# A fused decoder layer on Trainium2: the stacks of the first attention by way of DRAM in another order, and the second input's projections ahead

## What was changed

Every part of Q and K is written to DRAM as soon as it exists, and so often as the stack holds it (3, 2 and 1 copies; the source is broadcast), at the places of the stack. The weights' rows are reordered on the host, so that the features lie dimension by dimension and a stack is one plain array of 96 rows of 8 KB; one transfer reads it. ScalarE's next high part waits until the writes from before have landed. The second input's XT is requested in step 0 between K's parts, its projections run on TensorE ahead of step 1's row scores (VectorE's side of them too), and VectorE makes the constant rows of K1 and pick3 after the first low parts. The load of later XTs moves ahead of the read of the K stack.

```diff
--- before.py
+++ after.py
@@ -39,7 +39,7 @@
 NEG = -1.0e30
 
 
-Q1_PARTS, K1_PARTS = (0, 0, 1, 1, 0, 2), (0, 1, 0, 1, 2, 0)
+STACK_ROWS = (((0, 3, 1), (3, 5, 1), (5, 6, 1)), ((1, 6, 2), (2, 5, 2), (0, 1, 1)))
 MROW = 96
 
@@ -88,7 +88,7 @@
             return ctx.enter_context(nc.semaphore(name))
 
 
-        parts1_dram = nc.dram_tensor("parts1_dram", [6, D, S], BF16, kind="Internal").ap()
+        stacks1_dram = nc.dram_tensor("stacks1_dram", [2, 6, D, S], BF16, kind="Internal").ap()
 
 
         W1 = sb("W1", [P, 2, 3 * D])
@@ -237,6 +237,10 @@
 
             return not fixed(t) or 0 <= t - LAG[stage] < NB
 
+        def early(t):
+
+            return fixed(t) and t == 1
+
         def wait(eng, s, n):
 
@@ -318,16 +322,25 @@
 
                     return n if fixed(n) else sp.snap(n)
 
-                def bounce_out(scratch, parts, i, wrote):
-
-                    sp.dma_start(scratch[3 * i:3 * i + 3].rearrange("s (m p) t -> p s m t", p=P),
-                                 parts[:, i, :, :, :]).then_inc(wrote, 16)
-
-                def stack(dst, scratch, which, width, landed):
-
-                    for r, part in enumerate(which):
-                        sp.dma_start(dst[width * r:width * r + width, :, :], scratch[part].rearrange(
-                            "(h d) t -> d h t", d=width)).then_inc(landed, 16)
+                def bounce_out(i, part, ready, n, wrote):
+
+                    first, end, step = STACK_ROWS[i][part]
+                    copies = len(range(first, end, step))
+                    sp.wait_ge(ready, n)
+                    sp.dma_start(stacks1_dram[i, first:end:step].rearrange("s (p m) t -> p s (m t)", p=P),
+                                 parts1[:, i, part:part + 1, :, :].rearrange("p s m t -> p s (m t)")
+                                 .broadcast_to([P, copies, 2 * S])).then_inc(wrote, 16)
+
+                def stack(dst, i, wrote):
+
+                    sp.wait_ge(wrote, count(48 * p + 48))
+                    sp.dma_start(dst[0:MROW].rearrange("p h t -> p (h t)"), stacks1_dram[i].rearrange(
+                        "s (d h) t -> (s d) (h t)", d=D1)).then_inc(stacks1_in, 16)
+
+                def next_input():
+
+                    sp.wait_ge(proj1, count(3 * p + 3))
+                    sp.dma_start(XT[:], xT[:, :, bass.ds(count(p * S + S), S)]).then_inc(xT_in, 16)
 
                 if on("A", t):
                     wait(sp, v2_ready, count(a))
@@ -338,21 +351,24 @@
 
 
 
-                    wait(sp, stacks1_in, count(192 * p))
-                    sp.wait_ge(low1, count(2 * p + 1))
-                    bounce_out(parts1_dram, parts1, 0, q_out1)
-                    sp.wait_ge(q_out1, count(16 * p + 16))
-                    stack(Q1[:, odd], parts1_dram, Q1_PARTS, D1, stacks1_in)
-                    sp.wait_ge(low1, count(2 * p + 2))
-                    bounce_out(parts1_dram, parts1, 1, k_out1)
-                    sp.wait_ge(k_out1, count(16 * p + 16))
-                    stack(K1[:, odd], parts1_dram, [3 + x for x in K1_PARTS], D1, stacks1_in)
+                    wait(sp, stacks1_in, count(32 * p))
+                    bounce_out(0, 0, high1, count(2 * p + 1), q_out1)
+                    bounce_out(0, 1, mid1, count(2 * p + 1), q_out1)
+                    bounce_out(0, 2, low1, count(2 * p + 1), q_out1)
+                    if not fixed(t) or t > 0:
+                        stack(Q1[:, odd], 0, q_out1)
+                    bounce_out(1, 0, high1, count(2 * p + 2), k_out1)
+                    if fixed(t) and t == 0:
+                        next_input()
+                    bounce_out(1, 1, mid1, count(2 * p + 2), k_out1)
+                    bounce_out(1, 2, low1, count(2 * p + 2), k_out1)
+                    if fixed(t) and t == 0:
+                        stack(Q1[:, odd], 0, q_out1)
+                    elif not fixed(t) or t + 1 < NB:
+                        next_input()
+                    stack(K1[:, odd], 1, k_out1)
                 if fixed(t) and t == 0:
                     load_weights3()
-
-                if not fixed(t) or t + 1 < NB:
-                    sp.wait_ge(proj1, count(3 * p + 3))
-                    sp.dma_start(XT[:], xT[:, :, bass.ds(count(p * S + S), S)]).then_inc(xT_in, 16)
                 if on("C", t):
                     sp.wait_ge(out_ready, count(2 * c + 2))
...
@@ -462,6 +478,7 @@
             def high_part(t, i, fill):
 
                 act.wait_ge(proj1, 3 * t + 1 + i)
+                wait(act, (q_out1, k_out1)[i], 48 * t)
                 nc.scalar.activation(parts1[:, i, 0, :, :].rearrange("p m t -> p (m t)"), bank_of(fill),
                                      ACT.Copy).then_inc(high1, 1)
@@ -557,14 +574,15 @@
             def prepare_constants():
 
                 nc.vector.tensor_copy(identb[:], ident).then_inc(const_ready, 1)
+                for n, blocks in MASKS.items():
+                    for i, block_mask in enumerate(blocks):
+                        nc.vector.tensor_copy(masks[n][:, i * P:i * P + P], cst(block_mask)).then_inc(const_ready, 1)
+                dve.wait_ge(low1, 2)
                 for i in range(2):
                     nc.vector.tensor_copy(K1[MROW:P, i, :, :], cst("pick1", MROW, P).unsqueeze(2).broadcast_to([32, H1, S]))\
                         .then_inc(const_ready, 1)
                 nc.vector.tensor_copy(pick3[:], cst("pick3").unsqueeze(2).broadcast_to([P, H3, P]))\
                     .then_inc(const_ready, 1)
-                for n, blocks in MASKS.items():
-                    for i, block_mask in enumerate(blocks):
-                        nc.vector.tensor_copy(masks[n][:, i * P:i * P + P], cst(block_mask)).then_inc(const_ready, 1)
 
             def norm_stats(i, y, s):
@@ -697,6 +715,8 @@
                 if fixed(t) and t == 1:
                     dve.wait_ge(pool_ready, 8)
                     prepare_constants()
+                    rest1_of(t, 0, "Pq")
+                    rest1_of(t, 1, "Pk")
                 a, b, c1, c = (t - LAG[x] for x in ("A", "B", "C1", "C"))
                 for j in range(N_SC1):
                     if on("A", t) and j < 4:
@@ -713,7 +733,7 @@
                         norm_moments(0, ln1, N_LN1 * b + 2)
                 if on("A", t):
                     split_max(nmax1, nmaxp1, H1, max1, N_SC1 * a + N_SC1, msplit1, 2 * a)
-                if on("P", t):
+                if on("P", t) and not early(t):
                     rest1_of(t, 0, "Pq")
                 if on("C", t):
...
                     copy_max3(c)
-                if on("P", t):
+                if on("P", t) and not early(t):
                     rest1_of(t, 1, "Pk")
...
@@ -842,7 +862,7 @@
                 a = t - LAG["A"]
                 bank = row_ps[:, j % 2, :]
                 if j == 0:
-                    pe.wait_ge(stacks1_in, 192 * a + 192)
+                    pe.wait_ge(stacks1_in, 32 * a + 32)
                 if j >= 2:
                     pe.wait_ge(max1, N_SC1 * a + j - 1)
                 else:
@@ -1080,23 +1100,27 @@
 
             def run(t, odd):
                 b = t - LAG["B"]
-                wait_weights(pe, t)
-                if fixed(t) and t == 1:
+                q1, k1, v1 = Q1[:, 1 - odd], K1[:, 1 - odd], V1[:, 1 - odd]
+
+                def Pq(i, first=False):
+                    if on("P", t) and early(t) == first:
+                        project(t, "Pq", xT_in, 16 * t + 16, W1[:, :, 0:D], XT, i, proj1)
+
+                def Pk(i, first=False):
+                    if on("P", t) and early(t) == first:
+                        project(t, "Pk", xT_in, 16 * t + 16, W1[:, :, D:2 * D], XT, i, proj1)
+
+                def Pv(i, first=False):
+                    if on("P", t) and early(t) == first:
+                        P_v(t, i)
+
+                if early(t):
+                    for projection in (Pq, Pk, Pv):
+                        for i in range(4):
+                            projection(i, first=True)
                     pe.wait_ge(const_ready, 10)
                     pe.wait_ge(pool_ready, 8)
-                q1, k1, v1 = Q1[:, 1 - odd], K1[:, 1 - odd], V1[:, 1 - odd]
-
-                def Pq(i):
-                    if on("P", t):
-                        project(t, "Pq", xT_in, 16 * t + 16, W1[:, :, 0:D], XT, i, proj1)
-
-                def Pk(i):
-                    if on("P", t):
-                        project(t, "Pk", xT_in, 16 * t + 16, W1[:, :, D:2 * D], XT, i, proj1)
-
-                def Pv(i):
-                    if on("P", t):
-                        P_v(t, i)
+                wait_weights(pe, t)
 
                 def K2_(i):
                     if on("B", t):
@@ -1235,10 +1259,13 @@
         return np.stack([v.reshape(2, P) for v in vs]).transpose(2, 0, 1)
 
     w_out = g["L0_attn_w_out"].T.reshape(2, 2, 4, D1, D).transpose(0, 2, 1, 3, 4).reshape(D, D)
+    qkv = g["L0_attn_w_qkv"].reshape(3, D, D)
```

(4 more changed lines are left out.)

## What the kernel has to compute

```python
qkv = x @ w_qkv.T
q, k, v = jnp.split(qkv, 3, axis=-1)
q, k, v = (heads(q), heads(k), heads(v))
o = _windowed_global_attention(q, k, v)     # window 128, global prefix 16
o = o.transpose(0, 2, 1, 3).reshape(Bb, S_, Dm)
...
x = _layernorm(x + _L0_attn_ref(x, L0_attn_w_qkv, L0_attn_w_out), axis=-1)
x = _layernorm(x + _L0_xattn_ref(x, ctx_1024, ctx_1024, L0_xattn_wq_w, L0_xattn_wq_b, L0_xattn_wk_w, L0_xattn_wk_b, L0_xattn_wv_w, L0_xattn_wv_b, 1), axis=-1)
x = _layernorm(x + _L0_ffn_ref(x, L0_ffn_router_prob, L0_ffn_norm_w, L0_ffn_norm_b, L0_ffn_q_w, L0_ffn_q_b, L0_ffn_k_w, L0_ffn_k_b, L0_ffn_v_w, L0_ffn_v_b, L0_ffn_o_w, L0_ffn_o_b), axis=-1)
```

## The kernel as it stood

| what | value |
|---|---|
| median of 3 runs | 752.87 us (750.25 to 757.09) |
| the profiled execution's own time | 753.63 us, span 751.9 us |
| busy: TensorE, VectorE, ScalarE, GpSimd | 667.4 (89%), 487.9, 349.4, 254.9 us |
| chain that ended last | TensorE 75%, VectorE 12%, issue 6%, DMA 2% |
| parts written to DRAM | 32 transfers of 384 KB, 4.0 us to landing each |
| Q and K stacks read | 96 transfers of 128 KB each, 4.8 and 4.6 us to landing |
| XT (an input, transposed) read | 16 transfers of 256 KB, 5.8 us to landing |
| second step: Q and K products from 41.62 us on; V products from 45.10 us on | 3.33 us; 1.99 us |
| second step: K stack's six reads issued, which the third step needs | at 58.76 us |
| third step: its first four K2 products, at 68.52 us | 1.86 us |
| steady step: K stack's six reads issued; row scores of the next step | 174.38 us; from 188.3 us |

### Its profile

How to read it: one execution, slowest core, us unless ns; L and a number is a source line. 1 busy time by engine, 2 the same in 40 slices (tenths; PEclk the granted TensorE clock), 3 DMA queues, 4 the chain that set the end, 5 groups by cost and what they waited for, 6 DMA issues and landing times.

```text
span 751.9 us, 18018 instructions
## 1 busy us (share of the span) xinstructions
PE 667.4 (89%) x6177; PEld 493.8 (66%) x6192; DVE 487.9 (65%) x1802; ACT 349.4 (46%) x753; POOL 254.9 (34%) x444
## 2 busy tenths in 40 slices
PE   3285799999999999999999999999999999989664
PEld 3153577777776777677776777677777776657453
DVE  4254557686866687676867676777778586754432
ACT  2041444546363636445463646355554636354221
POOL 4040243434252433334342524324343425233010
PEclk9598999999999999999999999999999999999675
DMA  6945645437291826355372918264554627100000
GB/s 177 193 64 77 109 62 97 87 75 96 64 121 43 120 61 103 53 94 88 75 93 63 119 42 123 43 109 62 102 80 80 91 67 104 43 2 16 1 15 14
DMA packets 94510, 58.82 MB, mean 78 GB/s; under 512 B 5296, under 2 KB 89968, under 8 KB 94448
## 3 DMA queue, kind: packets, MB, share of 16 engines
q1 hardware_dynamic: 94448, 58.09, 45.1%
HBM read 41.30 MB, written 16.78 MB: 77 GB/s over the span
## 4 chain that ended last, share of the span: by engine, by line
PE 75%; DVE 12%; issue 6%; DMA 2%; ACT 2%; SPq 1%; POOL 1%; DVEq 0%; ACTq 0%; POOLq 0%
PE misc L792 10%; PE acc L792 7%; PE misc L798 7%; PE acc L992 6%; DVE rsum L689 4%; PE acc L1045 4%; PE misc L1068 4%; PE row_ps L859 4%; PE row_ps L792 3%; PE col_ps L965 3%; PE row_ps L875 2%; PE col_ps L1017 2%; DVE XN L760 2%; PE misc L924 2%; PE row_ps L854 2%
## 5 line engine op out<-in xcount | busy, mean ns | idle before, releaser
L392 POOL TENSOR_TENSOR parts<-rest,parts 128x512 bf16<-128x512 f32 x32 | 44.2, 1382 | 177.7 <-ACT parts L446 177.7
L656 DVE CUSTOM_DVE_ANT_0 unused<-row_ps,CST 128x256 f32<-128x256 f32 x256 | 92.5, 420 | 7.6 <-issue 7.2
L399 POOL TENSOR_TENSOR rstd<-vare,minus_half 128x2 f32<-128x2 f32 (+1 forms) x48 | 38.9, 810 | 160.7 <-DVE nmean L583 107.8
L384 POOL TENSOR_SCALAR_AFFINE_SELECT PT<-PT 128x512 f32<-128x512 f32 x128 | 82.1, 641 | 0.0
L689 DVE RECIPROCAL rsum<-acc 128x128 f32<-128x128 f32 (+1 forms) x64 | 36.9, 615 | 62.3 <-PE acc L992 62.3
L530 ACT ACTIVATE PT<-col_ps 128x512 f32<-128x512 f32 x128 | 69.3, 596 | 15.7 <-PE col_ps L1019 15.0
L792 PE MATMUL acc<-XT,W 128*128 128x256 f32 x256 | 71.4, 397 | 5.3 <-DMA XT<-in_xT 5.3
L646 DVE TENSOR_REDUCE nmax<-row_ps 128x4 f32<-128x512 f32 x64 | 43.4, 678 | 42.9 <-PE row_ps L854 31.9
L792 PEld LDWEIGHTS acc<-XT,W 128*128 128x128 f32 x256 | 47.0, 198 | 15.0 <-DMA W<-in_w_qkvT 5.3
L859 PE MATMUL row_ps<-K,Q 96*128 96x256 bf16 x256 | 49.6, 276 | 1.3 <-DVE nmax L656 0.9
L1017 PE MATMUL col_ps<-Q,K 128*128 128x256 bf16 x256 | 47.4, 277 | 3.0 <-DVE Q L641 0.7
(11 more groups left out here) (147 smaller groups left out, 1750.0 us busy)
## 6 DMA issues: line engine op xcount, KB each, us to landing
parts_dram<-parts SPq DMA_DIRECT2D x32, 384.0 KB, 4.0
Q<-parts_dram SPq DMA_DIRECT2D x96, 128.0 KB, 4.8
K<-parts_dram SPq DMA_DIRECT2D x96, 128.0 KB, 4.6
XT<-in_xT SPq DMA_DIRECT2D x16, 256.0 KB, 5.8
XR<-in_x SPq DMA_DIRECT2D x16, 256.0 KB, 2.8
CT<-in_ctxT SPq DMA_DIRECT2D x16, 256.0 KB, 3.3
out<-OUT SPq DMA_DIRECT2D x16, 256.0 KB, 3.1
W<-in_w_qkvT SPq DMA_DIRECT2D x1, 512.0 KB, 3.7
```

Source lines behind the costliest of these rows:

```text
L384: nc.gpsimd.affine_select(p, p, [[0, 4], [1, P]], ALU.is_ge, fill_zero, base=0, channel_multiplier=-1).then_inc(select1, 1)
L392: nc.gpsimd.tensor_tensor(parts[:, i, 2, :, :].rearrange("p m t -> p (m t)"), rest[:, i, :], parts[:, i, 1, :, :].rearrange("p m t -> p (m ...
L656: last = nc.vector.tensor_tensor_reduce(unused[:, h, :], row_ps[:, j % 2, u * S:u * S + S], mask_last[:], -1.0, 3.0e38, ALU.add, ALU.min, ...
```

## Forecast, written ahead of the run

The prediction took TensorE, busy 89% of the span, to bound the kernel, with gains only where it waits for the first attention's stacks: 752.9 - 6 - 3 - 8.3 = 735.6 us. It predicted 735.5 us, range 729 to 742.

## Measured

Change in run time: -2.7%.

The changed kernel takes 730.97 us (median of 4 runs, 729.46 to 731.73) beside 752.02 us for the kernel before: 0.9731 of its time, 95% interval 0.9685 to 0.9776, 21.05 us less. A later comparison of the same pair gave 732.13 us and 755.5 us, ratio 0.9696 (0.9648 to 0.9743). The profiled execution took 730.98 us, its span is 729.3 us; the profiled execution of the kernel before took 753.63 us, so the two profiles differ by 22.6 us, a little more than the medians.

A forecast was written before the change was run, and what follows sets the result against it.

The forecast's parts named there:

- First hole: TensorE's 19.85 us wait before the second step's row scores: scores start near 26 us instead of 32.22, 6 us saved.
- Second step: Projections (3.33 and 2.0 us) leave the stretch before the first transposed scores; VectorE's chain then binds, about 3 us back.
- Third step: Start of the third pipeline step: stacks requested around 30 us, the whole 7.49 us wait and slow start go, 8.3 us.
- half-speed start: Behind the third step's wait, four K2 products took 1.86 us; forecast to go with the wait, together 8.3 us.
- Steady steps: TensorE is busy 39.43 of 40 us there, so nothing moves by much, although the writes to DRAM double.
- The strongest way to the slower side: Single wide read plus doubled writes lands late, TensorE waits about 2 us per steady step, 765 us; slower: 0.02.

## Looking back

### Why the prediction was right

The prediction was 735.5 us, range 729 to 742, from three terms of 6, 3 and 8.3 us in the pipeline's first three steps, and nothing elsewhere. Measured: 730.97 us beside 752.02 us, so 21.05 us less where 17.3 us were forecast. The places and the causes were right in the main; inside the terms some estimates missed, and of the causes named for the stacks' earlier arrival the longer rows hardly count.

The main cause is that TensorE's two waits for the stacks of the first attention, 19.85 us ahead of the second step and 7.49 us ahead of the third, are shortened and filled. Of the 22.6 us between the two profiles 18.76 us are there when the fourth step turns (transposes) X1, the first block's output (113.09 us before, 94.33 us after). Two things share them. With the new way of the stacks alone that mark came 11.54 us earlier and the kernel took 738.69 us; with the early projections alone it came 10.31 us earlier and the kernel took 743.15 us, beside 752.88 us for the kernel before in the same comparison. The terms below are from one profile each; in a second profile of the changed kernel the mark came 16.18 us earlier (96.91 us) in place of 18.76, and single terms differed by up to 1.1 us between the two profiles.

**First hole, forecast 6 us, measured 6.48.** The forecast was that the second input's projections fill the wait and end at 25.6 us, after the stacks, so that the row scores start near 26 us; they started at 25.74 us. The size is right by luck, by two errors that cancel. XT, the transposed second input, was there at 17.46 us in place of the 18.5 forecast. Its projections then took 8.25 us (17.46 to 25.71 us) in place of 7.1: the first 16 matmuls took 6.53 us, in the first step 5.42 us. TensorE had been idle for 4.3 us before them, and the granted clock over these 8.25 us was 0.65, where it was 1.00 over the first step's projections, from which the 7.1 us were taken. The stacks, forecast for 24 us, came later: the K stack landed at 25.6 us, 0.1 us before the projections ended. So projections and stacks end almost together; in the second profile the projections ended at 23.75 us, the stack came last, and the row scores started at 25.35 us.

**Why the stacks come sooner.** The prediction named three causes: parts that leave early, larger pieces and rows, and a low part of K no longer slowed. On the kernel with the new stacks and without early projections, whose first wait is 12.66 us (19.85 us in the kernel before), parts of the change were undone one at a time, in one run each. Parts leaving together made the wait 15.54 us, six transfers per stack 16.92 us, and the copies of constants beside the low part 13.72 us. The prediction counted on larger pieces and longer rows. The largest cause is the single transfer over 96 partitions; longer rows alone did next to nothing: in the stretch of the K reads the queue moved 133 GB/s in six reads with rows of 8 KB, 141 GB/s in six with rows of 512 B, and 260 GB/s in one read over 96 partitions, with the DMA engines fully busy in all three. The slow low part costs through the Q stack, whose read stands behind its write: that read was requested 1.1 us later after the end of the first projections, the K stack's not.

The Trainium skill bears on this, in "SBUF — State Buffer", section "Door 1: The DMA port swizzle": a transfer's rate follows the number of SBUF ports that its partitions reach, and 16 neighbouring partitions reach 4 of 16 (104 GB/s measured there). This case agrees in direction: transfers of 16 partitions together stayed at 133 to 141 GB/s whatever their rows, above that figure, and the wide one at 260 GB/s. Six of them in a row, over 96 partitions in all, did not reach the wide one's rate, and the trace shows how: they landed one after another, 0.97 us apart with rows of 8 KB and 0.99 us apart with rows of 512 B, 128 KB each. Why they ran above the page's figure stays open, and no run here spread them over several queues.

**Second step, forecast 3 us, measured 3.84.** From the first row scores to the first transposed scores it fell from 15.62 to 11.78 us (11.60 us with early projections alone, 15.65 us with new stacks alone, so it is theirs). The prediction was that the projections leave this stretch and VectorE's chain then binds; so it is: TensorE waits 1.40 us for the split of the maxima and 1.65 us for the spread of them. The rest of the step gave back 0.55 us (11.33 for 10.78 us), at a granted clock of 0.88 for 1.00. TensorE had worked only 6.88 us of the 11.8 us before, at a clock of 0.68. In the second profile the first stretch took 12.55 us, so 3.07 us less than before.

**Third step, forecast 8.3 us, measured 9.0.** The whole wait went (17.20 - 9.77 = 7.43 us), and 1.56 us more by the fourth step's mark, where 0.8 was forecast for the half-speed start (the first four K2 products took 1.86 us before and 1.10 us after; 0.48 us more in the second profile). The prediction had both stacks requested around 30 us and in place long before the step. That step was off: they were requested at 33.01 and 42.05 us, since the writes of their parts queued behind other transfers (Q's, issued from 25.64 us on, landed at 33.0 us, K's were issued behind the read of the Q stack, from 33.38 us on, though K's last part was ready at 27.2 us). The K stack landed at 47.5 us, 2.5 us before the step's first row scores seen in the trace (50.04 us). With the new stacks alone the wait did not vanish but stood at 2.32 us; with early projections and the old way of the stacks it vanished. So the early projections close this hole and the new stacks only narrow it, and as both act on it their gains do not add: 11.54 + 10.31 us against 18.76. Why the early projections close it follows from the traces: they let Q's parts leave at 25.64 us, where with the new stacks alone they left at 37.13 us (34.84 us for 46.70 us with the old way of the stacks).

**Steady steps, forecast nothing.** Right: 0.83 us over 13 steps, although the bytes written to DRAM rise from 16.78 to 29.36 MB. The strongest way to the slower side, a stack that lands late in every step, did not come: DMA's busy share of the span fell from 45.1% to 32.6%.

**What the sum missed.** 1.5 us in the head (the terms above came 0.5, 0.8 and 0.7 us larger, less the 0.5 us given back), 0.8 us in the steady steps, and 3.01 us in the drain. These are for the two profiles, which lie 22.6 us apart; the medians lie 21.05 us apart. The last is the same 673 matmuls at a mean granted clock of 0.81 for 0.79. In kernels whose edits act nowhere in the drain it took between 97.45 us (clock 0.85) and 104.92 us (0.76), so 3 us there are no evidence that the change acts on it; yet two profiles of the changed kernel gave 99.56 and 99.70 us, and whether its timing brings the clock up sooner there stays open. The changed kernel itself, profiled twice, differed by 2.58 us up to the fourth step's mark, at a granted clock of 0.81 in two stretches there where the first profile had 0.92 and 0.89. A range of 13 us was therefore not too wide for a sum of 17.

### What to carry to other kernels

Look in the prologue of a pipeline for the engine's long waits and price a change there wait by wait; two cures of one wait do not add, so ask which of them closes it and what is left for the other. When a stack or layout change goes by way of DRAM, let each piece leave as soon as it exists and bring it back in one transfer over as many partitions as possible: here one transfer over 96 partitions about doubled the rate at the same DMA busy share, while longer rows over 16 partitions gave at most a tenth. Where a pipeline fills and drains, TensorE is idle for a part of the time, and here the granted clock spread the same work by 2.58 us in the head and 7.5 us in the drain; so judge an edit by marks close behind it and from several profiles, not by the end of one span.

### What the runs showed of the hardware that was not expected

GpSimd's low part of K took 2.77 us beside VectorE's f32 to bf16 copies and 1.26 us without them, and the two copies 5.45 us in place of 4.50 us. The Trainium skill, "SBUF — State Buffer", section "Who interferes with whom", has it that a VectorE copy or cast in a two-port mode and a GpSimd instruction exclude each other, whoever comes first. The kernel before:

```profile
L561 DVE CAST K<-CST x2: 2290/2764/3237, 12.4 to 14.6; 32x4096 bf16<-32x4096 f32 x2
...
12.96 2.77 POOL L392 TENSOR_TENSOR parts<-rest,parts 128x512 bf16<-128x512 f32 x1 [0.64 <-ACT parts L446]
```

The numbers agree within 0.3 us: the first copy took 2.29 us, as long as either does alone, and ended near 14.7 us. The low part, begun at 12.96 us, ended at 15.73 us, 1.0 us after that, where it takes 1.26 us alone, and the second copy took 3.24 us, 0.95 us longer than alone.

Rows of 8 KB were hardly faster than rows of 512 B for transfers of 16 partitions (they landed 0.97 and 0.99 us apart for the first stack, 0.93 and 1.03 us in a steady step), although longer rows were one of the reasons given beforehand for an earlier stack.
